# Attention in a fused audio tower: probability times value as three fp32r products, the value tile projected last, and a new order of VectorE's work

## What was changed

The values matmul `at_ov` becomes three matmuls on fp32r operands. For that ScalarE's two copies out of PSUM (`v_rows`, `pT_out`) now round to fp32r, and VectorE gets two new operations: `v_low` once in a group and `p_low` four times. The transposed tile in PSUM (`tp`) is now released by `p_low`, not by ScalarE's copy, and the values matmuls wait for `p_low`. The value weights are loaded and projected as the sixth tile in place of the second, so the four q tiles are projected and roped one slot earlier, and `v_out` moves to the end of ScalarE's group. VectorE's order in a group, and ScalarE's order of `o_split` and `pT_out`, are redone. `vT` now shares its memory with `pT_hi`.

```diff
+TILE_AT = (0, 2, 3, 4, 5, 1)
+VALUES = TILES - 1
...
-        src = self.w_qkv[bass.ds(g, 1), j, :, :].rearrange("a p n -> (a p) n")
+        src = self.w_qkv[bass.ds(g, 1), TILE_AT[j], :, :].rearrange("a p n -> (a p) n")
...
-        vT = sb("at_vT", [P, QT])
-        v = [sb(f"at_v{i}", [P, QB, D]) for i in range(2)]
+        v_hi, v_lo = (sb(f"at_v{n}", [P, QB, D], F32R) for n in ("hi", "lo"))
         probs = sb("at_probs", [P, HEADS, P])
-        pT = sb("at_pT", [P, HEADS * P])
+
+        vT, pT_hi = landing(nc, ctx, "at_pThi", [P, HEADS * P])
+        pT_lo = sb("at_pTlo", [P, HEADS * P], F32R)
...
@@ -741,7 +746,7 @@
                 def pT_out(n):
                     after(act, pT_mm, n + 1)
                     after(act, ov_mm, n)
-                    act.copy(pT[:, :], tp[:, :]).then_inc(pT_done, 1)
+                    act.copy(pT_hi[:, :], tp[:, :]).then_inc(phi_done, 1)
...
                 def v_out(s):
-                    after(act, proj_done, tile_at(s, 1) + 1)
-                    act.copy(vT[:, :], proj[:, 1, :]).then_inc(vT_done, 1)
-
-                def v_rows(s, par):
+                    after(act, proj_done, tile_at(s, VALUES) + 1)
+                    act.copy(vT[:, :], proj[:, VALUES % 2, :]).then_inc(vT_done, 1)
...
+                def v_rows(s):

                     after(act, v_turned, s + 1)
-                    act.copy(v[par][:, :, :], tp[:, :].rearrange("p (b d) -> p b d", d=D)).then_inc(v_done, 1)
+                    act.copy(v_hi[:, :, :], tp[:, :].rearrange("p (b d) -> p b d", d=D)).then_inc(vhi_done, 1)
...
                     split(("o", 2),)
-                    if nxt:
-                        v_out(s + 1)
                     if att:
+                        o_split(n)
                         if not turn:
                             pT_out(n + 1)
-                        o_split(n)
...
                     split(("w", 1, 3),)
                     if att:
+                        o_split(n + 1)
                         pT_out(n + 2)
-                        o_split(n + 1)
                         soft(n + 3, 3)
                     split(("w", 1, 4),)
                     if att:
+                        o_split(n + 2)
                         pT_out(n + 3)
-                        o_split(n + 2)
                     split(("w", 1, 5))
                     if att:
                         o_split(n + 3)
                     split(("w", 2, 0))
+                    if nxt:
+                        v_out(s + 1)
...
             def _(dve):
                 def rope_out(s, par, j):

-                    n = s * ROPED + (j if j == 0 else j - 1)
+                    n = s * ROPED + j
                     src = proj[:, j % 2, :]
-                    dst = kT[par][:, :] if j == 0 else qT[par][:, j - 2, :]
+                    dst = kT[par][:, :] if j == 0 else qT[par][:, j - 1, :]
...
+                def v_low(s):
+                    after(dve, vhi_done, s + 1)
+                    dve.tensor_tensor(v_lo[:, :, :], tp[:, :].rearrange("p (b d) -> p b d", d=D),
+                                      v_hi[:, :, :].bitcast(F32), ALU.subtract).then_inc(vlo_done, 1)
+
+                def p_low(n):
+                    after(dve, phi_done, n + 1)
+                    dve.tensor_tensor(pT_lo[:, :], tp[:, :], pT_hi[:, :].bitcast(F32), ALU.subtract)\
+                       .then_inc(plo_done, 1)
...
+                    if att:
+                        v_low(s)
                     if turn:
                         top_of(n, 0)
                         rows.low(dve, qt + 1, proj, 0)
                         normalize(n)
                         top_of(n + 1, 1)
                         rows.low(dve, qt + 1, proj, 1)
+                        p_low(n)
                         normalize(n + 1)
                         rows.low(dve, qt + 1, proj, 2)
+                        p_low(n + 1)
                         rows.low(dve, qt + 1, proj, 3)
                     elif att:
                         top_of(n, 0)
@@ -908,26 +927,34 @@
                     if att:
                         low_o(s, 0)
                         low_o(s, 1)
+                        if not turn:
+                            top_of(n + 1, 1)
                     if nxt:
                         rope_out(s + 1, 1 - par, 0)
                     if att and not turn:
-                        top_of(n + 1, 1)
+                        p_low(n)
                     if nxt:
...
                     if att:
                         if not turn:
                             normalize(n + 1)
+                        low_o(s, 2)
+                        o_split(n)
                         top_of(n + 2, 2)
-                        o_split(n)
-                        low_o(s, 2)
                         low_o(s, 3)
+                    if nxt:
+                        rope_out(s + 1, 1 - par, 1)
+                    if att:
+                        if not turn:
+                            p_low(n + 1)
                         normalize(n + 2)
                     if nxt:
                         low_w(s + 1, 3)
                         rope_out(s + 1, 1 - par, 2)
                     if att:
+                        o_split(n + 1)
                         top_of(n + 3, 3)
-                        o_split(n + 1)
+                        p_low(n + 2)
                         add(qt, n, 0, nxt)
                         normalize(n + 3)
...
                     if att:
                         o_split(n + 2)
+                        p_low(n + 3)
                         add(qt, n + 1, 1, nxt)
...
-                    if nxt:
-                        rope_out(s + 1, 1 - par, 5)
...
-                    if j == 3:
-                        after(pe, vT_done, s + 1)
+                    if j == 1:
+                        after(pe, vT_done, s)
                     else:
-                        after(pe, roped, s * ROPED + {0: -1, 1: 0, 2: 1, 4: 2, 5: 3}[j])
+                        after(pe, roped, s * ROPED + (0 if j == 0 else j - 1))
...
                 def turn_probs(s, n, b):
                     after(pe, probs_done, n + 1)
                     if b == 0:
-                        after(pe, v_done, s + 1)
+                        after(pe, vlo_done, s + 1)
                     else:
-                        after(pe, pT_done, n)
+                        after(pe, plo_done, n)
...
-                def values(n, par, b):
-                    after(pe, pT_done, n + 1)
+                def values(n, b):
+                    after(pe, plo_done, n + 1)
                     after(pe, olo_done, n)
-                    pe.matmul(ov[:, :], v[par][:, b, :], pT[:, :], start=True, stop=True).then_inc(ov_mm, 1)
+                    pe.matmul(ov[:, :], v_hi[:, b, :], pT_hi[:, :], start=True, stop=False)
+                    pe.matmul(ov[:, :], v_lo[:, b, :], pT_hi[:, :], start=False, stop=False)
+                    pe.matmul(ov[:, :], v_hi[:, b, :], pT_lo[:, :], start=False, stop=True).then_inc(ov_mm, 1)
...
                 def turn_v(s):
                     after(pe, vT_done, s + 1)
-                    after(pe, pT_done, s * QB)
+                    after(pe, plo_done, s * QB)
```

More of the change, by code:

```diff
@@ L612, in attention_stage @@
         rope_mul = sem("at_rope_mul")
-        v_turned, v_done = sem("at_v_turned"), sem("at_v_done")
+        v_turned, vhi_done, vlo_done = sem("at_v_turned"), sem("at_vhi_done"), sem("at_vlo_done")
         sc_done, top_done, ntop_done = sem("at_sc_done"), sem("at_top_done"), sem("at_ntop_done")
         exp_done, rtotal_done, probs_done = sem("at_exp_done"), sem("at_rtotal_done"), sem("at_probs_done")
-        pT_mm, pT_done, ov_mm = sem("at_pT_mm"), sem("at_pT_done"), sem("at_ov_mm")
+        pT_mm, phi_done, plo_done, ov_mm = sem("at_pT_mm"), sem("at_phi_done"), sem("at_plo_done"), sem("at_ov_mm")
         ohi_done, olo_done = sem("at_ohi_done"), sem("at_olo_done")
@@ L620, in attention_stage @@
         prime(nc, [whi_done, wlo_done, wohi_done, wolo_done, ahead,
-                   proj_done, roped, vT_done, rope_mul, v_turned, v_done, sc_done, top_done, ntop_done, exp_done,
-                   rtotal_done, probs_done, pT_mm, pT_done, ov_mm, ohi_done, olo_done, out_mm, added])
+                   proj_done, roped, vT_done, rope_mul, v_turned, vhi_done, vlo_done, sc_done, top_done, ntop_done,
+                   exp_done, rtotal_done, probs_done, pT_mm, phi_done, plo_done, ov_mm, ohi_done, olo_done, out_mm, added])
         def steps(e, first, step):
@@ L772, in step @@
                     if att:
-                        v_rows(s, par)
+                        v_rows(s)
                     if turn:
@@ L1052, in step @@
                         rows.turn(pe, qt + 1, proj, 1)
-                        values(n, par, 0)
+                        values(n, 0)
                         turn_probs(s, n + 1, 1)
@@ L1060, in step @@
                             if 2 <= j and not (turn and j == 2):
```

(2 more changed lines are left out.)

## The computation

```python
h = h + _L0_attn_ref(_layernorm(h, axis=-1), L0_attn_Wq, L0_attn_Wk, L0_attn_Wv, L0_attn_Wo)
...
q = (hidden_states @ Wq.T)   # k, v likewise
q = q * cos + _rotate_half(q) * sin
k = k * cos + _rotate_half(k) * sin
scores = jnp.einsum('bgrqd,bgkd->bgrqk', qg, k) / jnp.sqrt(HD)
attn = jax.nn.softmax(scores.astype(jnp.float32), axis=-1)
out = jnp.einsum('bgrqk,bgkd->bgrqd', attn, v)
return out @ Wo.T
```

## The kernel as it stood

| | before |
|---|---|
| median time of three runs | 3009.76 us |
| profiled execution, its own time | 3008.69 us |
| its span | 3007.0 us |
| TensorE (PE) busy | 2797.8 us, 93% |
| VectorE (DVE) busy | 1781.2 us, 59% |
| ScalarE (ACT) busy | 985.2 us, 33% |
| mean granted TensorE clock | 0.966 |
| PE busy from 1000 to 1500 us, inside attention | 489.22 of 500 us, clock 0.99 |

### One profiled run, no edit

One profiled execution on the slowest core, in us unless ns is written; L12 is line 12 of the kernel. 1 busy time (PEld: TensorE's weight loads), 2 busy tenths in 40 slices (PEclk: granted clock), 3 DMA queues, 4 the chain that ended last, 5 costly groups with the idle time before them and its releaser, 6 DMA issues. The chain is left out here.

```text
span 3007.0 us, 37373 instructions
## 1 busy us (share of the span) xinstructions
PE 2797.8 (93%) x13193; PEld 2280.7 (76%) x13193; DVE 1781.2 (59%) x3197; ACT 985.2 (33%) x2026; POOL 129.9 (4%) x76
## 2 busy tenths in 40 slices
PE   7994899999899999989999998999999888749999
PEld 6772688888788888877888887888888766548888
DVE  4887565566665555667665566766556556563322
ACT  3453333333333323333333234333323324431110
POOL 2110000000000000000000000000000000241100
PEclk9996899999999999999999999999999998979999
DMA  5320322223222222312222221222222111010000
GB/s 111 77 57 0 113 75 78 76 73 98 63 92 77 77 77 77 98 61 81 91 77 77 77 83 57 96 94 77 77 77 77 56 57 42 1 71 22 29 28 29
DMA packets 55468, 207.19 MB, mean 69 GB/s; under 512 B 6784, under 2 KB 7168, under 8 KB 53312
## 3 DMA queue, kind: packets, MB, share of 16 engines
q1 hardware_dynamic: 55360, 205.79, 21.5%
HBM read 197.37 MB, written 8.39 MB: 68 GB/s over the span
## 5 line engine op out<-in xcount | busy, mean ns | idle before, releaser
L987 PE MATMUL at_proj<-qr_xhi,at_whi 128*128 128x512 f32 x1536 | 628.5, 409 | 13.2 <-DVE at_wlo L869 8.8
L989 PE MATMUL at_proj<-qr_xhi,at_wlo 128*128 128x512 f32 x1536 | 602.5, 392 | 0.0
L988 PE MATMUL at_proj<-qr_xlo,at_whi 128*128 128x512 f32 x1536 | 601.1, 391 | 0.0
L987 PEld LDWEIGHTS at_proj<-qr_xhi,at_whi 128*128 128x128 f32 x1536 | 290.2, 189 | 77.0 <-DVE at_wlo L869 9.4
L988 PEld LDWEIGHTS at_proj<-qr_xlo,at_whi 128*128 128x128 f32 x1536 | 290.5, 189 | 63.5 <-issue 7.5
L989 PEld LDWEIGHTS at_proj<-qr_xhi,at_wlo 128*128 128x128 f32 x1536 | 289.5, 188 | 63.7
L1032 PE MATMUL at_out<-at_wohi,at_ohi 128*128 128x512 f32 x1008 | 312.2, 391 | 6.2 <-DVE at_wolo L874 4.2
L1032 PE MATMUL at_out<-at_wohi,at_olo 128*128 128x512 f32 x1008 | 311.3, 390 | 0.0
L1032 PE MATMUL at_out<-at_wolo,at_ohi 128*128 128x512 f32 x1008 | 311.2, 390 | 0.0
L744 ACT COPY at_pT<-at_tp 128x512 f32<-128x512 f32 x128 | 75.2, 588 | 598.5 <-PE at_tp L1008 598.5
L865 DVE TENSOR_TENSOR at_olo<-at_ov,at_ohi 128x512 fp32r<-128x512 f32 x128 | 88.5, 692 | 307.0 <-ACT at_ohi L749 307.0
(11 more groups left out here) (238 smaller groups left out, 4215.9 us busy)
## 6 DMA issues: line engine op xcount, KB each, us to landing
at_wstage<-in_w_qkv_dram SPq DMA_DIRECT2D x192, 512.0 KB, 3.6
at_ostage<-in_w_o_dram SPq DMA_DIRECT2D x128, 512.0 KB, 4.5
cv_x<-in_x_dram SPq DMA_DIRECT2D x32, 512.0 KB, 6.7
out_dram<-h SPq DMA_DIRECT2D x16, 512.0 KB, 2.6
fn_w_lo_raw<-in_w_t_dram SPq DMA_DIRECT2D x8, 512.0 KB, 7.1
fn_qka_lo_raw<-in_qka_t_dram SPq DMA_DIRECT2D x5, 512.0 KB, 5.8
sc_fhi_raw<-in_dft_fwd_dram SPq DMA_DIRECT2D x4, 512.0 KB, 7.8
sc_chi_raw<-in_lag_cos_dram SPq DMA_DIRECT2D x2, 512.0 KB, 9.9
```

The source lines that it names most:

```text
L987: pe.matmul(proj[:, j % 2, :], hi[:, w], x_hi[:, k, :], start=(k == 0), stop=False)
L988: pe.matmul(proj[:, j % 2, :], hi[:, w], x_lo[:, k, :], start=False, stop=False)
L989: last = pe.matmul(proj[:, j % 2, :], lo[:, w], x_hi[:, k, :], start=False, stop=(k == KT - 1))
```

## Forecast, written ahead of the run

TensorE was taken to bound attention, busy 489 of 500 us there. The terms -21 + 7 + 5 - 2 gave about -11 us, so 2999 us, between 2986 and 3012.

## Measured

The kernel now needs 1.3% less time.

The changed kernel takes 2971.15 us (median of four runs, 2970.4 to 2972.51), beside 3010.97 us for the kernel before in the same comparison: a ratio of 0.9869, 95% interval 0.9851 to 0.9886. The forecast was 2999 us with a range from 2986 to 3012: the direction was right, the gain of 40 us more than three times the 11 us that were forecast.

A forecast was written before the change was run, and what follows sets the result against it.

The forecast's parts named there:

- The products save 21 us: Values matmuls: three fp32r matmuls, 0.69 us, replace a plain fp32 one, 0.85 us, saving 0.16 us 128 times: about 21 us.
- A new wait of 0.25 us in each ordinary group gives 7 us back: Slots 1 and 2: one v_low and one p_low delay row 1's probabilities; 0.25 us in some 28 groups, 7 us lost.
- The groups that change quarter and the last group wait on longer chains, 5 us lost: Three groups changing quarter and the last group: an extra subtraction each before values lengthens chains, some 5 us lost.
- Without the last rope the first scores start earlier, 2 us saved once: First scores: projecting the value tile last takes a 2.9 us rope off their chain, once, about 2 us saved.

## Looking back

### Why the gain was larger than forecast

Some words first. A group is one key and value head on four rows, and there are 32; three of them change quarter, which means that TensorE also transposes the normalized next four rows. A rope is the rotary step, four VectorE operations of 2.9 us together on a projected tile; the coefficients are the scale and shift with which those next rows are normalized. Ordinary groups are the 25 that neither change quarter, nor follow the second or third change, nor are the first or the last.

The measured gain has two parts of about equal size, and the forecast, 21 us saved by the products and 10 us lost by the rest, had the first right and the second with the wrong sign. The first is the products: a plain fp32 values matmul holds TensorE 0.85 us and three fp32r products 0.68. With the plain matmul put back alone, in the changed order, the kernel took 2990.85 us, a ratio to the kernel before of 0.9949 in place of 0.9869: new order and added subtractions together gain 15 us where 10 were to be lost. The second is the order: value tile last and the new VectorE order, with plain values and no new subtraction, took 2991.72 us against 3005.81, a ratio of 0.9948.

- "The products save 21 us": right. They save 0.68 us in each of 25 ordinary groups, 17 us there, and 17.5 us (by the profiles' attention stretch) to 24 us (by the ratios) in all. Three values of a group save 0.17 to 0.18 us each. At the fourth, a projection follows, and values and projection together take 6.12 us in place of 6.34.
- "A new wait of 0.25 us in each ordinary group gives 7 us back": right place, wrong size. The wait at the transposes of a group's second row is about 0.1 us in 6 ordinary groups and nothing in 19; ordinary groups take 63.14 to 63.33 us after the change, so against the shortest it costs a mean of 0.05 us, some 1 us in all. The forecast let the probabilities come 0.9 us later, with 0.8 us to spare before TensorE wanted them; counted from the start of the first row's values, they come 0.5 to 0.7 us later. A part of the difference is the size of the two added subtractions: the next operation starts 0.61 us after one of them (1196.91 to 1197.52), not after its record's 0.69. With it the forecast's own sum leaves a wait of 0.16 us: 1.22 for the two, less 0.42 of idle time and 0.8 to spare, and 0.16 by which TensorE comes earlier. Why most groups have none was not tried.
- "The groups that change quarter and the last group wait on longer chains, 5 us lost": this step failed, and its sign was wrong. The added wait was foreseen and is there: TensorE's waits ahead of the values grew from 4.3 to 9.7 us. What was missed is that in the kernel before the last rope stood ahead of the coefficients on VectorE: it can't start until the sixth projection ends, so the coefficients, which need nothing of that projection, were done 1.6 us after TensorE began the next group. With the value tile projected last, no rope is left there, and they are done 3.3 us ahead of that group. VectorE and TensorE in the changed kernel, the last of the coefficients and the start of the group:

```profile
1307.23 0.15 DVE L182 SCALAR_TENSOR_TENSOR qr_shift<-qr_mv,qr_root 128x4 f32<-128x4 f32 x1
...
1310.71 0.60 PE L1068 MATMUL at_tp<-ident,at_pThi_raw 128*128 128x128 f32 x4
```

  The three groups that change quarter fell from 242.83 to 233.05 us; with plain values and no new subtraction the order alone takes them to 234.42. In the kernel before, moving only the coefficients ahead of that rope gave 9 us (3005.81 to 2996.83), and these groups took 234.78 us. With a rope's worth of unused work put back behind the last projection of the changed kernel, and the first scores waiting for it, the kernel took 2992.44 us, a ratio of 0.9953 in place of 0.9869.
- "Without the last rope the first scores start earlier, 2 us saved once": right. The first projections and the first group fell from 102.70 to 99.62 us (99.66 with the order alone, so it is the order's), and the wait of 2.5 us for `at_q` became one of 0.7 us for the copy of the value tile.
- The last group, counted in the same term: the longer chain is there, and more than paid for. Its waits ahead of transposes and values grew from 3.9 to 5.6 us, yet the group fell from 46.14 to 42.58 us. The order alone gives the fall (41.36 us), the moved coefficients don't (46.06). Which of the moved operations does it wasn't tried: the wait for `at_wolo` fell from 4.2 to 3.0 us and those for `at_olo` under the outputs from 5.3 to 2.5 (`at_wolo` and `at_olo` are the low parts of the output weights and of the attention output).

So the forecast's fault was to read the new order only for what it adds to the tight slots, not for what it takes from in front of work that nothing in the diff names. The row that would have told it was in the waits of the kernel before: three waits of TensorE for `qr_xn`, 4.3 us, one at each change of quarter.

The two undone parts add up: the order alone shortened the attention stretch by 17.9 us (2119.2 to 2101.3), undoing the products alone lengthened that of the changed kernel by 17.5 (2083.7 to 2101.2), and the whole change shortened it by 35.5.

### What to carry to other kernels

When a change moves an operation that waits for the bottleneck engine, list what stands behind it in the same engine's queue: work that is free of that wait can start earlier, which pays where something waits for it. The cheap form of that gain is to move the independent work ahead, which was worth 9 us here with two lines. A plain fp32 matmul that moves 512 columns was exchanged here for three fp32r products at a gain (0.85 us for 0.68); VectorE, which makes the low parts, had idle time for them near those slots, and the ordinary groups lost some 1 us in all. What the exchange does without such idle time was not tried. Added operations are to be counted by the distance of their starts (0.61 us here), not by their durations (0.69).

### What the runs showed of the hardware

- The distance from a plain fp32 matmul to the next start is not always its whole cost. Ahead of a projection the next start comes only 0.45 us after it, in place of 0.85 us, and that first matmul then takes longer. Kernel before:

```profile
1249.75 1.02 PE L1014 MATMUL at_ov<-at_pT,at_v 128*128 128x512 f32 x2
1250.20 0.80 PE L987 MATMUL at_proj<-qr_xhi,at_whi 128*128 128x512 f32 x1
1250.84 0.40 PE L988 MATMUL at_proj<-qr_xlo,at_whi 128*128 128x512 f32 x1
```

  The step to the following matmul is 0.64 us in place of 0.23: only the sum over values and projection is a cost, 6.34 us before and 6.12 after.
- A wait of TensorE costs more than itself. With the rope's time put back, the group at the second change of quarter lost 4.5 us, though the wait for the normalized rows is 1.5 us and the one for the probabilities grew from 2.4 to 3.7; the granted clock of that stretch fell from 0.96 to 0.92, so more of it ran at 1.2 GHz of the two levels, 1.2 and 2.4, after the longer idle time; TensorE was busy 2.2 us longer there with the same work. The page "TensorE: Matmul & The Clock Gate" of the Trainium skill, section Part 1, says that the array's default state is throttled, at half its clock, and that activity releases it; the trace agrees: in the kernel before, three projection matmuls behind the waits of that stretch take 1.28 us (1347.16 to 1348.44) at a granted clock of 0.50, and 0.68 us in an undisturbed one.
